# Folding the qkv bias into the centred weights, with another order of work on every engine

**Profile.** How to read it: one execution, slowest core, us unless ns; L and a number is a source line. 1 busy time by engine, 2 the same in 40 slices (tenths; PEclk the granted TensorE clock), 3 DMA queues, 4 the chain that set the end, 5 groups by cost and what they waited for, 6 DMA issues and landing times.

```text
span 259.1 us, 7596 instructions
## 1 busy us (share of the span) xinstructions
PE 231.6 (89%) x2551; PEld 166.5 (64%) x2551; DVE 197.6 (76%) x597; ACT 178.4 (69%) x361; POOL 141.0 (54%) x402
## 2 busy tenths in 40 slices
PE   8787879799999999999999999999999989897550
PEld 3453446577777777777777677777777757565440
DVE  3518476778889898989898989898989796937621
ACT  1442477787978787878787878787878767775410
POOL 5012323434448484848484857575766565672834
PEclk9999599999999999999999999999999999999975
DMA  5344121122222231313141403140422220000000
GB/s 177 125 123 141 41 88 59 56 90 62 85 61 85 61 105 53 115 48 103 53 126 31 134 28 120 34 133 22 134 54 84 73 71 23 3 20 23 20 20 20
DMA packets 24165, 18.81 MB, mean 73 GB/s; under 512 B 3136, under 2 KB 23744, under 8 KB 24128
## 3 DMA queue, kind: packets, MB, share of 16 engines
q1 hardware_dynamic: 23840, 17.35, 22.1%
q10 hardware_dynamic: 288, 0.98, 1.1%
HBM read 12.03 MB, written 6.29 MB: 71 GB/s over the span
## 4 chain that ended last, share of the span: by engine, by line
PE 80%; DVE 7%; ACT 5%; issue 3%; POOL 2%; DMA 1%; ACTq 0%; POOLq 0%; SPq 0%
PE wide L873 12%; PE wide L861 11%; PE wide L665 7%; PE wide L691 6%; PE wide L785 6%; PE wide L808 6%; PE wide L741 4%; PE wide L771 4%; PE wide L841 3%; PE wide L681 3%; PE wide L748 3%; PE wide L821 2%; PE wide L655 2%; DVE nmax_q L976 2%; PE wide L795 2%
## 5 line engine op out<-in xcount | busy, mean ns | idle before, releaser
L976 DVE TENSOR_REDUCE nmax_k<-wide 128x16 f32<-128x1024 f32 x32 | 39.2, 1224 | 14.1 <-PE wide L691 14.1
L390 POOL TENSOR_SCALAR var<-mv 128x2 f32<-128x2 f32 x64 | 15.8, 246 | 44.1 <-DVE mv L959 41.4
L976 DVE TENSOR_REDUCE nmax_q<-wide 128x16 f32<-128x1024 f32 x32 | 38.9, 1217 | 0.1
L392 POOL TENSOR_TENSOR rstd<-var,neg_half 128x2 f32<-128x2 f32 x48 | 34.3, 715 | 4.0
L873 PE MATMUL wide<-cst,hsq 128*128 128x128 f32 x256 | 34.2, 289 | 2.2 <-ACT hsq L595 2.2
L544 ACT ACTIVATE eq_t<-wide 128x1024 f32<-128x1024 f32 x32 | 32.6, 1019 | 3.3 <-PE wide L748 3.3
L552 ACT ACTIVATE ek<-wide 128x1024 f32<-128x1024 f32 x32 | 32.9, 1028 | 2.3 <-PE wide L771 2.1
L873 PEld LDWEIGHTS wide<-cst,hsq 128*128 128x128 f32 x256 | 31.0, 198 | 4.4 <-ACT hsq L595 2.8
L431 POOL CAST parts_k<-nmax_k 128x16 bf16<-128x16 f32 x32 | 6.3, 198 | 47.3 <-DVE nmax_k L976 47.3
L861 PE MATMUL wide<-x_t,wfc_t 128*128 128x256 f32 x128 | 31.1, 386 | 0.6 <-ACT x_t L583 0.6
L1054 DVE SCALAR_TENSOR_TENSOR cnt<-y_sb,cnt 128x256 f32<-128x256 f32 x64 | 27.9, 436 | 2.2
(11 more groups left out here) (108 smaller groups left out, 498.0 us busy)
## 6 DMA issues: line engine op xcount, KB each, us to landing
stack<-parts_dram SPq DMA_DIRECT2D x128, 64.0 KB, 2.3
xin<-in_x_dram SPq DMA_DIRECT2D x16, 128.0 KB, 2.4
parts_dram<-hi SPq DMA_DIRECT2D x16, 128.0 KB, 1.7
parts_dram<-lo SPq DMA_DIRECT2D x16, 128.0 KB, 1.8
out_dram<-xo SPq DMA_DIRECT2D x16, 128.0 KB, 1.9
cst<-in_rest_dram ACTq DMA_DIRECT2D x1, 704.0 KB, 4.1
cst<-in_front_dram SPq DMA_DIRECT2D x1, 321.0 KB, 3.1
ind<-in_indicator_dram ACTq DMA_DIRECT2D x1, 256.0 KB, 4.3
```

What stands on the lines that cost most here:

```text
L392: pool.tensor_tensor(rstd[k][p][:, :], var[k][:, :], exponent[:, :], ALU.pow).then_inc(s_rstd[k], 1)
L976: dve.tensor_reduce(nm[:, t, :], w.rearrange("p (h m) -> p h m", h=H), AX_X, ALU.max, negate=True).then_inc(s_done[t], 1)
```

**Starting point.**

- time, median of 3 runs: 260.49 us (260.47 to 261.21)
- the profiled execution: its time, its span: 260.9 us, 259.1 us
- TensorE matmul busy: 231.6 us (89%), 2551 matmuls
- VectorE busy: 197.6 us (76%)
- ScalarE busy: 178.4 us (69%)
- GpSimd busy: 141.0 us (54%)
- chain that ended last, by engine: TensorE 80%, VectorE 7%, ScalarE 5%

**Task.**

```python
def layernorm(x): return (x - mean(x)) / sqrt(var(x) + 1e-5)

def favor_features(data, proj):                 # q and k: (b, 16, 256, 8) -> (b, 16, 256, 64)
    dn = data / sqrt(8)
    comb = einsum('bhnd,md->bhnm', dn, proj) - 0.5 * sum(dn * dn)
    comb = comb - max(comb, axis=-1)
    return exp(comb) / sqrt(64) + 1e-6

def attention(x):
    q, k, v = split_heads(x @ qkv_w.T + qkv_b)  # qkv_b is not zero
    q_p, k_p = favor_features(q, pm), favor_features(k, pm)
    out = q_p @ (k_p.T @ v) / (q_p . sum(k_p) + 1e-6)
    return merge_heads(out) @ proj_w.T + proj_b

def ffn(x):
    y = square(relu(x @ W_fc.T)) @ W_proj.T
    return spikes(y, steps=5) / 5               # mem = 0.9 mem + y - reset; count of mem > 1

x = x + layernorm(attention(layernorm(x)))
x = x + layernorm(ffn(layernorm(x)))
```

**Patch.** The normalised x now has its mean taken off and a constant 1/16 added (GpSimd computes the shift, two small operations per sequence; ScalarE adds it with the scale). Each column of the centred q, k, v weights gets bias / (128/16) added, by a product of one row at the start, so the constant channel sum carries the bias. The bias products of V, the bias operands of the split, and two halves of the split's operations go away. All engines get another order of stages, some with another lag (`t - 6` for the second feed-forward product instead of `t - 5`, `t - 3` for the K features instead of `t - 2`), the stages use other PSUM banks with the waits that these need, and the idle products at the start are placed anew. SyncE's list changes its order too: the store of the high part moves from the end of step t (sequence t-1) to the start of the next.

```diff
+OFFSET = 1.0 / 16
...
-XT = (4, 4)
-QK = (1, 1)
-V = (2, 2)
-FQ0 = (2, 2)
+XT = (7, 7)
+QK = (7, 7)
+V = (0, 0)
+FQ0 = (4, 4)
 FQ1 = (2, 2)
-PQT = (0, 0)
-FT0 = (6, 6)
-FT1 = (6, 6)
-FK0 = (0, 0)
-FK1 = (6, 6)
-PKT0 = (3, 3)
-PKT1 = (2, 0)
-KV = (5, 5)
-KVT = (5, 5)
-OUT = (4, 4)
-TROUT = (5, 5)
-ATT = (4, 4)
-PROJ = (4, 4)
-X1T = (3, 3)
-FF1 = (2, 2)
-Y = (5, 5)
+PQT = (6, 6)
+FT0 = (0, 0)
+FT1 = (2, 2)
+FK0 = (4, 4)
+FK1 = (2, 2)
+PKT0 = (6, 6)
+PKT1 = (1, 1)
+KV = (4, 4)
+KVT = (1, 1)
+OUT = (1, 1)
+TROUT = (7, 7)
+ATT = (7, 7)
+PROJ = (6, 6)
+X1T = (1, 1)
+FF1 = (0, 0)
+Y = (0, 0)
...
+            pool.memset(spread[:, :], 1.0 / (OFFSET * D)).then_inc(s_zero, 1)
...
             def rstd_x(b):
+                p = b % 2
                 wait(pool, s_xn, 2 * upto(b - 1))
                 power(0, b, EPS_LN, neg_half)
+                pool.wait_ge(s_rstd[0], b + 1)
+                pool.tensor_tensor(xmean[:, :], mv[0][p][:, :, 0], rstd[0][p][:, :], ALU.mult).then_inc(s_xmean, 1)
+                pool.wait_ge(s_xmean, b + 1)
+                pool.tensor_scalar(shift[p][:, :], xmean[:, :], -1.0, OFFSET, ALU.mult, ALU.add).then_inc(s_shift, 1)
...
             for t in range(STEPS):
+                inverse_var_x1(t - 5)
+                rstd_x(t)
                 rstd_spikes(t - 7)
                 output(t - 7)
-                rstd_x(t)
-                inverse_var_x1(t - 5)
                 rstd_proj(t - 4)
+                split_k(t - 2, 1)
                 split_k(t - 2, 0)
-                split_k(t - 2, 1)
                 split_q(t - 2)
...
             def scale_x(b):
                 p = b % 2
-                act.wait_ge(s_rstd[0], b + 1)
+                act.wait_ge(s_shift, b + 1)
                 wait(act, s_xt, upto(b - 1))
                 for t in range(NT):
-                    act.activation(xn[p][:, t, :], xin[b % NX][:, t, :], ACT.Copy,
+                    act.activation(xn[p][:, t, :], xin[b % NX][:, t, :], ACT.Identity, bias=shift[p][:, t:t + 1],
                                    scale=rstd[0][p][:, t:t + 1]).then_inc(s_xn, 1)
...
+                wait(act, s_lo, upto(b - 1))
+                act.activation(hi[p][:, :, :].rearrange("p j n -> p (j n)"), one_bank(QK, b),
+                               ACT.Copy).then_inc(s_hi, 1)
...
+                exp_q(t - 4, 1)
+                copy_kv(t - 4)
                 copy_x_t(t - 1)
+                square(t - 6)
+                copy_v(t - 2)
+                if t == 2:
+                    other_weights()
+                add_kv_sum(t - 4)
+                high_parts(t - 1)
+                copy_parts_k(t - 3, 1)
+                copy_parts_k(t - 3, 0)
+                scale_y(t - 6)
+                copy_x1_t(t - 5)
+                exp_k(t - 3, 1)
                 exp_k(t - 3, 0)
-                scale_y(t - 6)
-                add_kv_sum(t - 4)
-                copy_parts_k(t - 3, 1)
-                copy_x1_t(t - 5)
-                high_parts(t - 1)
-                exp_k(t - 3, 1)
+                rectify(t - 5)
                 copy_parts_q(t - 3)
-                rectify(t - 5)
                 copy_att_t(t - 4)
-                square(t - 5)
-                exp_q(t - 3, 1)
-                copy_v(t - 1)
-                if t == 1:
-                    other_weights()
-                copy_kv(t - 3)
                 scale_x(t)
                 exp_q(t - 3, 0)
-                copy_parts_k(t - 2, 0)
...
-            pe.matmul(psum[3][:, 0:3 * P], centre, wqkv_raw, start=True, stop=True).then_inc(s_wcentre, 1)
+            pe.matmul(psum[2][:, 0:3 * P], centre, wqkv_raw, start=True, stop=False)
+            wait(pe, s_brow, 16)
+            wait(pe, s_zero, ZEROED)
+            pe.matmul(psum[2][:, 0:3 * P], spread[:, :], bias_row[:, :], start=False, stop=True).then_inc(s_wcentre, 1)
...
             def v_products(b):
                 pe.wait_ge(s_xnt, b + 1)
-                wait(pe, s_wcopy, 5)
-                wait(pe, s_bias, 7)
+                wait(pe, s_wcopy, 3)
                 wait(pe, s_vsb, upto(b))
-                wait(pe, s_maxq[1], upto(b - 1))
-                wait(pe, s_ptk_sb[1], upto(b - 1))
-                wait(pe, s_relu, upto(b - 3))
+                wait(pe, s_expq[0], upto(b - 1))
                 for t in range(NT):
                     o = one_bank(V, b)[:, t * D:(t + 1) * D]
-                    pe.matmul(o, pick[:, :], bias3[:, 0:D], start=True, stop=False)
-                    mm = pe.matmul(o, xn_t[b % 2][:, t * P:(t + 1) * P], wv_t[:, :], start=False, stop=True)
+                    mm = pe.matmul(o, xn_t[b % 2][:, t * P:(t + 1) * P], wv_t[:, :], start=True, stop=True)
                 mm.then_inc(s_v, 1)
...
             def ffn_in(b):
                 pe.wait_ge(s_x1t_sb, b + 1)
-                wait(pe, s_maxq[1], upto(b + 3))
-                wait(pe, s_ptk_sb[1], upto(b + 3))
+                wait(pe, s_vsb, upto(b + 4))
                 wait(pe, s_x1t_sb, upto(b + 1))
-                wait(pe, s_relu, upto(b))
+                wait(pe, s_ysb, 2 * upto(b))
                 for c in range(FC):
                     mm = pe.matmul(two_banks(FF1, b)[:, c * N:(c + 1) * N], wfc_t[:, c, :], x1_t[b % 2][:, :],
                                    start=True, stop=True)
@@ -865,51 +875,62 @@
             @batch
             def ffn_out(b):
                 pe.wait_ge(s_hsq, b + 1)
-                wait(pe, s_kvb, upto(b + 3))
-                wait(pe, s_att, upto(b + 2))
-                wait(pe, s_ysb, 2 * upto(b))
+                wait(pe, s_vsb, upto(b + 5))
+                wait(pe, s_expq[0], upto(b + 3))
+                wait(pe, s_relu, upto(b + 1))
                 for t in range(NT):
                     for c in range(FC):
                         mm = pe.matmul(one_bank(Y, b)[:, t * D:(t + 1) * D], hsq[b % 2][:, c, t * P:(t + 1) * P],
                                        wpr_t[:, c, :], start=(c == 0), stop=(c == FC - 1))
...
-            keep_busy(4)
+            keep_busy(3)
             for t in range(STEPS):
+                k_features(t - 3, 1)
+                if t == 3:
+                    keep_busy(2)
+                k_features(t - 3, 0)
+                out_product(t - 4)
                 qk_products(t - 1)
-                if t == 1:
-                    keep_busy(8)
+                if t == 2:
+                    keep_busy(10)
+                if t == 3:
+                    keep_busy(3)
+                ffn_out(t - 6)
                 k_parts_transpose(t - 3, 1)
+                if t == 3:
+                    keep_busy(2)
+                k_parts_transpose(t - 3, 0)
+                out_transposes(t - 4)
                 x1_transposes(t - 5)
-                out_transposes(t - 4)
                 k_subtraction(t - 3, 1)
-                q_parts_transposes(t - 3)
+                k_subtraction(t - 3, 0)
                 ffn_in(t - 5)
                 att_transposes(t - 4)
+                q_features(t - 2, 1)
+                q_parts_transposes(t - 3)
                 kv_product(t - 3)
+                q_features_t(t - 3, 0)
                 q_features_t(t - 3, 1)
+                q_features(t - 2, 0)
                 projection(t - 4)
+                kv_transposes(t - 3)
                 v_products(t - 1)
                 if t == 1:
+                    keep_busy(4)
+                if t == 1:
                     other_weights()
+                if t == 1:
                     keep_busy(4)
                 if t == 2:
-                    keep_busy(8)
-                k_features(t - 2, 0)
-                kv_transposes(t - 3)
-                q_features_t(t - 3, 0)
-                q_features(t - 2, 0)
+                    keep_busy(2)
+                x_transposes(t)
+                if t == 0:
+                    keep_busy(2)
+                if t == 1:
+                    keep_busy(2)
                 if t == 2:
-                    keep_busy(8)
-                ffn_out(t - 5)
-                k_parts_transpose(t - 2, 0)
-                k_features(t - 2, 1)
-                x_transposes(t)
-                if t < 2:
                     keep_busy(2)
-                k_subtraction(t - 2, 0)
-                q_features(t - 2, 1)
-                out_product(t - 3)
...
             def low_parts(b):
                 p = b % 2
-                dve.wait_ge(s_hi, 2 * (b + 1))
+                dve.wait_ge(s_hi, b + 1)
                 wait(dve, s_lo_dram[p], 16 * (b // 2))
-                for j in range(2):
-                    dve.scalar_tensor_tensor(lo[p][:, j, :], one_bank(QK, b)[:, j * N:(j + 1) * N], bq[:, j:j + 1],
-                                             hi[p][:, j, :], ALU.add, ALU.subtract).then_inc(s_lo, 1)
+                dve.tensor_tensor(lo[p][:, :, :].rearrange("p j n -> p (j n)"), one_bank(QK, b),
+                                  hi[p][:, :, :].rearrange("p j n -> p (j n)"), ALU.subtract).then_inc(s_lo, 1)
...
+                stats_proj(t - 5)
```

(84 more changed lines are left out.)

108 lines of the change are left out of this document (50 added, 58 removed).

**Estimate beforehand.** TensorE was taken to bound the kernel, the step falling from 13.25 to 12.55 us; 260.5 - 9 saved in the steps + 1.5 lost at the ends = 253.0 us, range 249.0 to 257.5.

**Outcome.** Run time went down by 3.2%.

| | before | after |
|---|---|---|
| time, median | 260.68 us (4 runs) | 252.28 us (4 runs, 251.8 to 253.0) |
| ratio after/before | | 0.9675, 95% interval 0.9659 to 0.969 |
| span of the profiled execution | 259.1 us | 249.9 us |
| TensorE matmul busy, matmuls | 231.6 us, 2551 | 223.0 us, 2519 |
| VectorE, ScalarE, GpSimd busy | 197.6, 178.4, 141.0 us | 194.7, 176.6, 141.9 us |

The account below looks back on a forecast made before the run.

Parts of the forecast that it names:

- The main cause: On TensorE in the middle: it bounds the kernel, so work it no longer does shortens the step, about 0.7 us together.
- V's bias products: On TensorE, the two bias products of V go: 0.12 to 0.2 us saved a step.
- Two round trips between 64-row and 128-row tiles: On TensorE, tile changes fall from 12 to 8 a step: 0.26 us a round trip, 0.52 for two.
- GpSimd's two small operations fit its slack: On GpSimd, the two small operations added per sequence were claimed to fit its slack.
- a step of 12.55 us: TensorE's step after the change, from 13.25 us less about 0.7 us.
- 1.5 us lost at the ends: At the ends: longer pipeline, last product and K features one step later, first weights waiting for a bias row; 1.5 us lost.
- about 9: Over 12 to 14 steps in the middle: 8.4 to 9.8 us saved, taken as 9 in the sum.
- The strongest way to the other side: First feed-forward product finds its input not copied: 1.2 us stall a step over 12 steps, 14.4 against 9, about 266 us.

**Why the prediction was right, and where its steps were off.**

The prediction was 253.0 us (249.0 to 257.5); measured were 252.28 against 260.68, a ratio of 0.9675 (0.9659 to 0.969).

**The main cause, as it was forecast: TensorE was full, and it has less to do per step.** Before, TensorE was busy for 143.38 of 144 us in the middle and the step (from one sequence's first feed-forward product to the next one's) was 13.25 us. In the changed kernel the undisturbed steps take 12.45 us, most of the others 12.68. The 0.80 us are made of two terms:

- *V's bias products, 0.22 us.* The prediction said 0.12 to 0.2. With these two products alone left out, the old kernel's step was 13.03 us and its time 257.32 us, against 260.83 for the old kernel beside it. The term was sized a little low because not only the two bias products went (0.06 us each in the chain of waits): V's own two products, with no bias product between them, take 0.45 us instead of twice 0.28.
- *Two round trips between 64-row and 128-row tiles, 0.58 us*, what is left of the 0.80. The prediction said 0.52, from 0.11 us going into 64-row work and 0.15 coming out. One round trip taken out of the old kernel shortened its stretch of TensorE's list by 0.27 us (1.84 to 1.57). One put back into the new order, with the shift held constant so that TensorE alone set the step, lengthened its stretch by 0.54 us, of which 0.25 is put down to a later start behind an exponential and 0.29 to the changes. The Trainium skill, in "TensorEngine Tiling (Array Packing)", section "Key Properties", says that a change of the tiling mode, not just of the tile, drains TensorE. The trace agrees in that a change costs time in both directions: the same eight feature products take 0.33 us behind 128-row work and 0.22 behind 64-row work, and two transposes 0.37 us behind 64-row work and 0.22 behind 128-row work.

**What the prediction passed over: fewer changes of shape pay only in an order that the other engines can follow.** It took the new order, lags and banks as no more than the means. Three edits of the old order show that they are needed too. With the KV transposes moved ahead of the first K features, one round trip less and 0.27 us less on TensorE, the step was 13.09 us in the mean and the time 0.9976 of before. With the x transposes also moved ahead of the second K features the step was 13.77 us and the kernel 3% slower: the x transposes share a PSUM bank with the projection and wait 0.30 us for VectorE's residual, and the K features behind them start later. From these features to the transposes of Q's parts it takes 4.53 us in that order, with TensorE idle for 0.39 us until GpSimd has split the maxima, and 4.54 us in the old order: there a way through VectorE and GpSimd was already as long as TensorE's work, so that a saving in this stretch would have been worth nothing. The old kernel's twelfth step shows it: 1.34 us of TensorE's work had run out there, and the step still took 13.24 us. With the x transposes moved behind the last Q features instead the step was 14.03 us, because the output product behind them writes the same bank and waits 0.89 us for ScalarE's copy, which that edit had also put behind an exponential. With the new order and banks none of these waits shows in the middle of the trace. How much each single part of the new arrangement contributes was not tried.

**A step that was wrong: that GpSimd's two small operations fit its slack.** GpSimd is idle for a third of the step, but these operations are in a ring: statistics of x, GpSimd's power, the shift, ScalarE's scaling of x, Q's exponential, the KV transposes that wait for its bank, K features, maxima, and the statistics of the next x behind them on VectorE. They take 0.55 us of it. In six of the nine full steps after the first two ScalarE waits about 0.25 us for the shift, and the step is 12.68 instead of 12.45 us. In the other three, of 12.71 to 12.91 us, TensorE waits for transfers into the stack instead, which the prediction did not count either; why these come late there stays open. With the shift made constant and these two operations gone, no step had the wait for the shift and seven of eleven were 12.45 us. Its time was 249.45 us, but these 2.8 us are not what the folded bias costs: in the profiled executions the 15 steps took as long as with the shift (181.54 and 181.52 us), as the waits for transfers grew from 0.81 to 2.05 us in all. Of the 2.2 us between the two spans, 1.34 are the last 16 second feed-forward products: 2.05 us at a granted clock of 1.00 with the constant shift, 3.39 us at one that fell to 0.50 without. So a step of 12.55 us was forecast and mostly 12.68 measured, as 0.10 us more was saved and 0.23 lost.

**A step that was wrong: 1.5 us lost at the ends.** In the profiled executions the 15 steps between the first and the last feed-forward product gave 8.4 us where about 9 were forecast. 7.8 of them fell in the first 12, and 1.3 of these in the twelfth alone (13.24 before, 11.90 after), in which the x transposes and the products of Q and K have run out. The ends gained 0.8 us instead of losing 1.5: 1.4 gained ahead of the first of these products, 0.6 lost behind the last. At the start of the old kernel TensorE idled 1.87 us at 24 us and 0.78 us ahead of the Q and K products at 26.86; the granted clock was 0.65 from 24 to 28 us and 0.50 (1.2 GHz) from 28 to 32, and those products took 2.04 us instead of 1.13. The changed kernel had the full clock there, and 0.81 from 36 to 45 us. The mean up to the first feed-forward product was 0.97, against 0.93 before. How much of the 1.4 us is the clock and how much the order stays open. That the time came out about 0.7 us from the forecast is in part luck: in the profiled executions the ends came out 2.3 us better than forecast and the steps 0.6 us worse, and within a step 0.10 us and 0.23 us worked against each other.

**The strongest way to the other side did not come.** The prediction named a stall of 1.2 us a step, if the first feed-forward product found its input not yet copied. It finds it copied: in a full step the copy ends at 126.63 us, the product starts at 126.73, and TensorE shows no idle time ahead of it.

**What to carry to other kernels.**

Where one in-order engine is full, count in its list every change of tile shape and every tiny product of another type, price them from pairs of equal instructions in different neighbourhoods, and take out those that go. Then, before trusting the sum, follow for each moved stage who frees its PSUM bank and who waits for its result: one exchange in a list can close a ring through an engine that looked idle enough. A step at the end of the pipeline, in which a full engine has less to do, shows whether the step would shrink with its work. An added operation on an engine with slack is free only if it isn't on the way from one step of the ring to the next.

**What the runs showed of the hardware.**

On TensorE a round trip between 64-row and 128-row tiles cost 0.27 and 0.29 us in two different orders, the second figure after 0.25 us of a later start is taken off; that is the time of about ten of the f16 feature products. Two operations of GpSimd on 128x2 elements, 0.20 and 0.19 us by their records, took 0.55 us from the end of the one before them. ScalarE's scaling of x (128x128, two operations) took 0.88 us as an identity with a bias operand and 0.68 us as a copy without one. The last 16 second feed-forward products took 3.39 us where the granted clock fell to 0.50 and 2.05 us at 1.00, in two kernels that both idled 2.20 us ahead of them.
